# A transformer layer with gated linear attention: x of three token groups is transposed by DMA instead of by TensorE and ScalarE

## What was changed

For the groups o = 1, 2 and 3 in the order of the first stage, the four sets of eight TensorE transposes (`halves_T`) and the four ScalarE copies (`transposed`) of a group are gone. SyncE issues 32 `dma_start_transpose` in their place, one for each 128x128 block of float16 (four tiles x two parts x four feature blocks), from `hl` to `X[n % 2]`, both in SBUF. They stand in the rounds with dt = 2, behind the load of a weight slice and ahead of the store of that round's projected set. Group 0 and the transposes of the second stage stay on TensorE. The waits that counted the copies now count `x_T[n]`, 16 for each of the 32 transfers.

```diff
@@ SyncE, in each round r
                     if o < 2:
-                        sp.wait_ge(hl_out, 4 * (o + 1))
+                        if o == 0:
+                            sp.wait_ge(hl_out, 4)
+                        else:
+                            sp.wait_ge(x_T[o], 16 * 8 * NT)
                         sp.dma_start(xnT_far[o], X[o][:].rearrange("p a t n -> p (a t n)")).then_inc(X_far[o], 16)
                 if r + 2 < len(SLICES):
                     load_slice(r + 2)
+                if dt == 2 and o + 1 < G:
+                    n = o + 1
+                    if n >= 2:
+                        sp.wait_ge(X_far[n % 2], 16)
+                        sp.wait_ge(proj, 16 * (n - 1))
+                    for j in range(NT):
+                        sp.wait_ge(ln_lo, 4 * n + j + 1)
+                        for h in range(2):
+                            for t in range(DT):
+                                sp.dma_start_transpose(X[n % 2][:, h, t, j * P:(j + 1) * P],
+                                                       hl[:, j, h, t * P:(t + 1) * P]).then_inc(x_T[n], 16)
                 if o in SPILLED:
@@ ScalarE, in each round r
                 projected(r, 1)
-                if o + 1 < G and dt == 3:
-                    n = o + 1
-                    if n >= 2:
-                        act.wait_ge(X_far[n % 2], 16)
-                    for j in range(NT):
-                        transposed(n, X[n % 2], j, x_bank[j % 2])
                 quantise(r + 1)
@@ VectorE, normalise(n)
                 if n:
-                    dve.wait_ge(hl_T, 4 * n)
+                    if 2 <= n <= G:
+                        dve.wait_ge(x_T[n - 1], 16 * 8 * NT)
+                    else:
+                        dve.wait_ge(hl_T, 4 if n == 1 else transposed_before(n))
@@ TensorE, in each round r
                     elif dt == 0 and m == 0:
-                        pe.wait_ge(hl_out, 4 * (o + 1))
+                        pe.wait_ge(x_T[o], 16 * 8 * NT)
                     project(r, m)
                     if m == 2:
                         quantised_back(r - 1)
-                    if o + 1 < G and dt == 3:
-                        if m >= 2:
-                            pe.wait_ge(hl_out, 4 * (o + 1) + m - 1)
-                        halves_T(o + 1, m, x_bank[m % 2])
```

More of the change, by code:

```diff
@@ L223, in layer_kernel @@
         back = [acc[1][:].bitcast(BF16), acc[3][:].bitcast(BF16)]
-        x_bank = [acc[2], acc[0]]
         x_in = sem("x_in")
@@ L266, in layer_kernel @@
         hl_out = sem("hl_out")
+        x_T = [sem(f"x_T{n}") for n in range(G)]
         y_T = sem("y_T")
@@ L310, in down_done, with transposed_before @@
             return (acc_ok, 4 * (g + 1)) if f == FT - 1 else (dn_mm, (FT - 1) * g + f + 1)
+        def transposed_before(n):
+            return 0 if n == 0 else 4 * (n - G + 1)
         def target(o, dt):
@@ L470, in transposed @@
             def transposed(n, dst, j, bank):
-                act.wait_ge(hl_T, 4 * n + j + 1)
+                act.wait_ge(hl_T, transposed_before(n) + j + 1)
                 src = bank[:].bitcast(F16).rearrange("p (h t c) -> p h t c", h=2, t=DT)
@@ L919, in output_projection @@
             def output_projection(g, j):
-                pe.wait_ge(hl_out, 4 * (G + g) + j + 1)
+                pe.wait_ge(hl_out, transposed_before(G + g) + j + 1)
                 for t in range(DT):
@@ L932, in turn @@
                 if kind == "hT":
-                    return [(hl_out, 4 * (G + g) + i + 1)]
+                    return [(hl_out, transposed_before(G + g) + i + 1)]
                 return [({"Ad": a_d_out, "Al": a_l_out, "U": u_out, "Y": y_out, "yT": y_nat}[kind], 4 * g + i + 1)]
```

## What the kernel has to compute

```python
def _layernorm(x, axis=-1, eps=1e-05):
    m = jnp.mean(x, axis=axis, keepdims=True)
    v = jnp.var(x, axis=axis, keepdims=True)
    return (x - m) / jnp.sqrt(v + eps)

# attention (xn is the normalised x)
q = (x @ Wq.T).reshape(b, l, H, K) * K ** (-0.5)
k = (x @ Wk.T).reshape(b, l, H, K)
v = (x @ Wv.T).reshape(b, l, H, V)
g = jax.nn.log_sigmoid(x @ Wg.T).reshape(b, l, H, K)
y, final_state = _gla_recurrence(q, k, v, g)
o = _layernorm(y, gamma, beta) @ Wo.T

# feed-forward
q_up, s_up = quantize_to_mxfp4(up_kernel, BLOCK_SIZE)
x = mxfp4_matmul(inputs, q_up, s_up, BLOCK_SIZE) + up_bias
x = jax.nn.gelu(x)
q_dn, s_dn = quantize_to_mxfp4(down_kernel, BLOCK_SIZE)
x = mxfp4_matmul(x, q_dn, s_dn, BLOCK_SIZE) + down_bias

# the layer
xn = _layernorm(x, axis=-1)
x = x + _L0_attn_ref(xn, ...) + _L0_ffn_ref(xn, ...)
```

## Baseline

| | |
|---|---|
| time, median of 3 | 759.32 us (756.84 to 763.18) |
| profiled execution, time | 763.32 us |
| profiled execution, span | 761.5 us, mean granted clock 0.939 |
| busy PE | 630.5 us (83%) |
| busy DVE | 469.4 us (62%) |
| busy ACT | 230.0 us (30%) |
| busy POOL | 194.9 us (26%) |
| DMA | 57.95 MB, q1 29,792 packets, 21.2% of 16 engines |

### Its profile

How to read it: one execution, slowest core, us unless ns; L and a number is a source line. 1 busy time by engine, 2 the same in 40 slices (tenths; PEclk the granted TensorE clock), 3 DMA queues, 4 the chain that set the end, 5 groups by cost and what they waited for, 6 DMA issues and landing times.

```text
span 761.5 us, 31289 instructions
## 1 busy us (share of the span) xinstructions
PE 630.5 (83%) x14680; PEld 349.3 (46%) x14728; DVE 469.4 (62%) x669; ACT 230.0 (30%) x320; POOL 194.9 (26%) x150
## 2 busy tenths in 40 slices
PE   0789999999937778778898798788888778888897
PEld 0334444454413444444455455455545445545453
DVE  5689898797992731976464296884297676060221
ACT  3536537254332111214311233130222313022350
POOL 1138252331101101114601131350121411321253
PEclk9999999999987777989999899899999979999999
DMA  9534825212227000005310000720100010010021
GB/s 278 184 138 151 288 99 181 82 57 84 83 83 251 3 4 5 3 4 205 129 61 4 4 3 3 252 86 5 59 3 4 16 45 4 4 59 5 3 56 55
DMA packets 33329, 57.95 MB, mean 76 GB/s; under 512 B 4784, under 2 KB 13104, under 8 KB 32176
## 3 DMA queue, kind: packets, MB, share of 16 engines
q1 hardware_dynamic: 29792, 55.65, 21.2%
q10 hardware_dynamic: 3408, 0.31, 0.4%
HBM read 37.07 MB, written 18.87 MB: 73 GB/s over the span
## 4 chain that ended last, share of the span: by engine, by line
PE 65%; DVE 14%; issue 12%; POOL 3%; ACT 2%; DMA 2%; SPq 0%; DVEq 0%; POOLq 0%; ACTq 0%
PE gla L940 18%; PE two L902 15%; PE acc L912 14%; PE acc L924 6%; PE gla L890 6%; PE two L890 3%; DVE Stmp L731 1%; DVE st L600 1%; DMA nat<-in_L_attn_x_dram 1%; POOL hid L429 1%; DVE nat L611 1%; DVE hh L796 1%; PE gla L992 1%; DVE S L732 1%; DVE qblk L757 1%
## 5 line engine op out<-in xcount | busy, mean ns | idle before, releaser
L457 POOL TENSOR_TENSOR hh<-hid,hh 128x512 f16<-128x512 f32 x64 | 79.8, 1247 | 398.8 <-ACT hh L566 398.8
L902 PE MATMUL two<-X,wup 128*128 128x512 f16 x512 | 134.4, 410 | 1.1 <-ACT wdn L498 1.1
L912 PE MATMUL acc<-wdn,hh 128*128 128x512 bf16 x464 | 121.1, 404 | 10.8 <-issue 10.3
L566 ACT ACTIVATE hh<-hid 128x512 f16<-128x512 f32 x64 | 40.3, 630 | 175.4 <-PE acc L912 175.4
L890 PE MATMUL gla<-X,wT 128*128 128x512 f16 x384 | 88.0, 379 | 5.5 <-ACT set L509 3.9
L890 PE MATMUL two<-X,wT 128*128 128x512 f16 x384 | 86.0, 379 | 7.7 <-ACT X L474 4.9
L559 ACT ACTIVATE hid<-two,bup 128x512 f32<-128x512 f32 x64 | 44.0, 687 | 146.2 <-PE two L902 146.1
L902 PEld LDWEIGHTS two<-X,wup 128*128 128x128 bf16 x512 | 49.6, 103 | 60.7 <-issue 14.0
L912 PEld LDWEIGHTS acc<-wdn,hh 128*128 128x128 f16 x512 | 49.4, 103 | 60.5 <-issue 14.2
L940 PE MATMUL gla<-Q,K 32*32 32x16 f32 x4096 | 47.3, 185 | 21.9 <-issue 21.9
L890 PEld LDWEIGHTS two<-X,wT 128*128 128x128 f16 x384 | 37.1, 98 | 52.5 <-ACT X L474 3.9
(11 more groups left out here) (126 smaller groups left out, 934.8 us busy)
## 6 DMA issues: line engine op xcount, KB each, us to landing
qkav_far<-set SPq DMA_DIRECT2D x8, 1024.0 KB, 5.0
wT<-qkav_far SPq DMA_DIRECT2D x8, 1024.0 KB, 10.1
nat<-in_L_attn_x_dram SPq DMA_DIRECT2D x8, 512.0 KB, 6.4
ynT<-in_L_ffn_up_kernel_dram SPq DMA_DIRECT2D x8, 512.0 KB, 4.0
ynT<-n_L_ffn_down_kernel_dram SPq DMA_DIRECT2D x8, 512.0 KB, 3.5
set<-qkav_far SPq DMA_DIRECT2D x4, 1024.0 KB, 8.6
nat<-in_L_attn_x_dram SPq DMA_DIRECT2D x16, 256.0 KB, 2.8
out_dram<-nat SPq DMA_DIRECT2D x16, 256.0 KB, 2.5
```

What stands on the lines that cost most here:

```text
L457: nc.gpsimd.tensor_tensor(hh[:, n % 2, 1, :], hid[:, n % 2, :], hh[:, n % 2, 0, :], ALU.subtract).then_inc(h_lo, 1)
L566: nc.scalar.activation(hh[:, n % 2, 0, :], hid[:, n % 2, :], ACT.Copy).then_inc(h_hi, 1)
L902: last = nc.tensor.matmul(two[f % 2][:], wup[:, t, f * P:(f + 1) * P], X[g % 2][:, b, t, :], start=(t == 0 and b == 0), stop=(t == DT - 1 ...
L912: last = nc.tensor.matmul(acc[j][:], hh[:, f % 2, b, j * P:(j + 1) * P], wdn[:, f, :], start=(f == 0 and b == 0), stop=(f == FT - 1 and b ...
```

## Forecast, written ahead of the run

TensorE was taken to pace the first stage, VectorE close behind. Late X after SyncE's issues, 12 to 14 us a group, gave about 40 us for three: 759 + 40 = 799, say 800 us, range 757 to 880.

## Timing with the edit

The kernel now needs 12.3% more time.

| | before | after |
|---|---|---|
| time, median | 761.25 us (756.84 to 764.1, 4 runs) | 855.39 us (849.92 to 857.89, 4 runs) |
| ratio to before | | 1.1233, 95% interval 1.1151 to 1.1315 |
| profiled execution, span | 761.5 us | 853.5 us |
| busy PE, DVE, ACT | 630.5, 469.4, 230.0 us | 630.7, 468.4, 218.7 us |
| first matmul of the second stage | 228.1 us | 326.3 us |

The kernel became 94 us slower. The busy times of TensorE and VectorE hardly moved and ScalarE's fell by 11 us, the copies that are gone, so the time went into idling. From the page after: the parts 1 and 3, the first words of part 4 (the chain that ended last), and the line of part 6 on the new transfers. The last column there is the median time from issue to landing.

What follows compares the result with a forecast made beforehand.

Steps and rivals of the forecast that it cites:

- What bounds the stage: First stage: TensorE sets the pace with VectorE close behind, busy 45.8 and 42.9 of 47 us around the first group boundary.
- The gain on TensorE: First stage: removing transposes (1.8 us) and the last copy's wait (1.5 us) saves at most 3.3 us a group, 10 for three.
- The price of an issue: SyncE, 32 DMA transposes a group: 0.5 to 1.1 us each, likeliest 0.7, so 22 us and some 2 to land.
- The queue behind them: SyncE's order: the next slice's load and the set's store stand behind the transposes, so late quantising can't fill the gap.
- How the delay adds up: Group boundaries: 22 us of issues against some 9 us available makes each first projection 12 to 14 us later.

## Afterwards

### Why the prediction was wrong in size and right in direction

The forecast was some 800 us, 40 more than before, in a range of 757 to 880. The kernel took 855.4 us, 94 more: inside that wide range, but more than twice the loss forecast.

**What bounds the stage: right.** It was forecast that TensorE sets the pace of the first stage, with VectorE close behind. The busy times of the two did not change, and the whole loss lies in that stage: it ends at 326.3 us instead of 228.1.

**The gain on TensorE: right as a bound.** Taking the transposes and the last copy off TensorE's path was put at 3.3 us a group, 10 us at most. With four wide DMA transposes a group in place of the 32 small ones the stage ended 4.9 us earlier and the kernel took 755.2 us against 761.8. The gain of a group was 3.06 us there, 9.2 for three; the 3.3 had in it a wait of 1.5 us for the last copy, where the trace of the kernel before has TensorE idle for 1.12 us. Of the 9.2 us, 2.2 went to longer waits for ScalarE's copies of the projected sets, and 1.7 to 12 matmuls that took 4.44 us instead of 2.75, in a stretch with a granted clock of 0.64.

**The price of an issue: wrong, and this is the step that failed.** No transposing DMA was in the trace, and the estimate was 0.5 to 1.1 us, likeliest 0.7, between a plain issue of 0.38 us and one of a whole X of 1.14 us. The trace shows 1.23 us for an issue and 1.27 us from one to the next, 40.7 us for the 32 of a group instead of 22 (41.97 and 40.64 in the other two groups). Two things were missed. A small plain copy in a row of such takes longer to issue than the load of a weight slice alone: 0.60 against 0.37 us (the first of a row 0.51). And transposing doubles it: the same blocks copied without transposing took 0.64 us apiece, and the kernel 803.9 us. The prediction's 0.7 us was about the price of the copies, and its 800 us about their time. At the true price the same sum works: 66.7 + 40.7 + 1.1 us to the last landing is 108.5, where TensorE did start; before it was 78.2, so 30.3 us are lost at the first boundary. Three times that and the 6.9 us of slow matmuls below are 98 us, by which the first stage grew.

**The main cause.** SyncE issues the 96 small DMA transposes one by one at 1.27 us each, and everything that the stage needs from SyncE stands behind them. TensorE waited 99.5 us in three waits for X, the transposed x that its projections read. The issue's cost is a fixed one of each instruction, not of blocks, bytes or the DMA engines: an issue that carries eight blocks took 1.34 us, and with four such a group the loss is gone (755.2 us). While the small ones were issued the DMA engines were busy for a share of 0.18.

The Trainium skill, page "DMA: Bandwidth & Descriptors", section "Rules for kernel authors", says to gather small transfers into a large one, as under 64 KB one pays mostly overhead. The trace agrees: the 32 KB transposes move 32,768 bytes in 1.27 us, 26 GB/s, those of 256 KB move 262,144 bytes in 1.5 us, 174 GB/s. The Trainium skill, page "Advanced Engine Details and Errata", section "X-Bar Transpose (TRN2)", calls transposing DMAs of this chip as fast as regular ones. For blocks of 32 KB the measurement says otherwise, 1.27 against 0.64 us, and decides.

**The queue behind them: right.** It was forecast that the next slice's load and the set's store would be late too, so that the quantising could not fill the gap. With TensorE's own transposes kept and the DMA transposes issued beside them into tensors that nothing reads, X was in time and the kernel still took 863.2 us: at the first boundary VectorE waited 34.4 us for the slice, and TensorE 26.1 us for a copy on ScalarE that stands behind the quantising. Late loads alone are enough for the loss. That a late X alone is enough is argued from TensorE's order, not shown.

**How the delay adds up: right.** It was forecast that the issues' sum, less the some 9 us that SyncE has from the slice load to the moment at which TensorE could start, is what TensorE waits. With only half of the transposes given to DMA, 16 a group, the issues took 20.3 us at the first boundary, TensorE was ready 9.8 us after the first of them and waited 11.7 us; the kernel took 787.4 us. The kernels compare best by the end of the first stage, the part that the edits touch:

| kernel | issues of a group, us | first stage ends, us |
|---|---|---|
| before | none | 228.1 |
| four wide transposes a group | 6.0 to 6.7 | 223.2 |
| 16 small transposes a group | 20.3 to 21.5 | 265.3 |
| 32 small plain copies a group | 20.5 to 21.5 | 264.6 |
| 32 small transposes a group | 40.6 to 42.0 | 326.3 |
| the same beside TensorE's own, unread | 41.4 to 41.7 | 323.0 |

The 16 transposes and the 32 plain copies of a group hold SyncE equally long, and the first stage ends at the same time. That their kernels took 787.4 and 803.9 us comes from the second stage, which neither touches.

**Left out: the clock.** Behind each wait TensorE's first 24 matmuls took 7.00, 8.16 and 7.76 us instead of 5.34, 6.9 us in all, because its granted clock had fallen to 0.50 while it was idle. The prediction had no term for it. Against it stands a second stage that was 6 us shorter than before (527.2 against 533.4 us). The change doesn't touch that stage, and its length lay between 520.3 and 538.5 us in the profiled kernels here, with no relation to what was changed, so this is not a gain of the change.

### What to carry to other kernels

Price a DMA by its issue first: count the instructions that one engine must issue, take a measured price of each (here 1.27 us for a transposing one and 0.64 us for a plain copy of a 32 KB block in a row of such), and set the sum against the time from the first moment at which they can be issued to the moment at which the result is wanted. Then look at what else stands behind them in that engine's order, since here late loads alone cost as much as late loads and a late result together. Where the sum doesn't fit, put more blocks into one instruction before giving up the idea: here 32 instructions a group cost 94 us over the kernel, and four with the same bytes made it about 1% faster (ratio 0.9897, interval 0.9815 to 0.9978).

### What the runs showed of the hardware

- A transposing DMA of SBUF to SBUF held SyncE for 1.23 us with one 128x128 float16 block and for 1.34 us with eight. The first of each row, with a slice load issued 0.4 us before it, took about as long (1.11 to 1.19 us), so the cost isn't that of a queue that fills up with transposes.
- The same 128x128 block as a plain copy took 0.51 us as the first and 0.60 us later in a row of 32. The issue of a slice load took 0.37 us alone and 0.63 us shortly behind a row of transposes or copies. Why is open.
- The small transposes landed 2.4 us after their issue began, the wide ones 4.1 us (medians).
